# A transformer block on one core: three query projections, the sums of output weights and the first maxima at new places

## The diff under test

The last three query projections (numbers 9 to 11) are no longer computed with the others. Each is cut into four pieces of two matmuls, and one piece follows each of the row tiles 1 to 12; ScalarE copies their results out later, one before and two after the signs of the last layer's weights. The sums of the absolute output weights (four matmuls of 512 columns after every second row tile from 16 on) become eight of 256 columns, one after each row tile from 16 on. The transposed maxima of unit 0 are moved to QS by two DMAs in ScalarE's queue, right behind its copy, in place of SyncE's. SyncE waits for five projections ahead of the loads of KN and KS, and no longer for twelve; KN is moved to another place in the local memory, since the normalised input is still read then. TensorE no longer waits for all twelve copies ahead of the row tiles, and GpSimd's preparation of the second query group waits for the sixth copy only.

```diff
-        rp = Region(xnl_at + 3 * TOK * 4)
+        rp = Region(sgkv_at)
         KN = rp("KN", [P, TOK], F32R)
...
+        WHOLE = 9
...
             sp.dma_start(RAWF[:], A["wf"]).then_inc(sem("wf_loaded"), 16)
-            sp.wait_ge(sem("proj_done"), len(PROJ))
+            sp.wait_ge(sem("proj_done"), len(EARLY))
             load_group(KN, 1, "kn_loaded")
             load_ks()
...
-            sp.wait_ge(sem("mt_done"), 1)
-            load_maxima(0, 0)
             sp.wait_ge(sem("ks_loaded"), KS_SEM)
...
             group_v(0, 0, 0, True)
-            pool.wait_ge(sem("ys_done"), len(PROJ))
+            pool.wait_ge(sem("ys_done"), PROJ.index(("q", 0, 1)) + 1)
             next_q(1)
             group_v(1, 1, 1, True)
             scaled_output()
+            pool.wait_ge(sem("ys_done"), len(PROJ))
...
-                while taken < len(PROJ) and taken < (3, 4, 5, 8, 12)[u]:
+                while taken < len(PROJ) and taken < (3, 4, 5, 8, WHOLE)[u]:
...
             act.activation(RAWO[:], RAWO[:], ACT.Abs).then_inc(sem("abso_done"), 1)
+            take(WHOLE)
             act.wait_ge(sem("wf_loaded"), 16)
             act.activation(SGF[:], RAWF[:], ACT.Sign).then_inc(sem("sgf_done"), 1)
+            for u in range(WHOLE + 1, len(PROJ)):
+                take(u)
...
             maxima(0, 0)
+            act.wait_ge(sem("mt_done"), 1)
+            for a in range(LANES):
+                act.dma_start(f32(QS[LANE * a + SROWS:LANE * a + MROWS, 0]).rearrange("p h (q c) -> p (h q) c", c=P),
+                              MT[MAXT * a:MAXT * a + MAXT, 0]).then_inc(sem("m_first"), 16)
...
-                    def project(u):
+                    def project(u, ks=range(KT)):
...
-                            for k in range(KT):
+                            for k in ks:
...
-                        ins.then_inc(sem("proj_done"), 1)
+                        if KT - 1 in ks:
+                            ins.then_inc(sem("proj_done"), 1)
...
-                    for u in range(3, len(PROJ)):
+                    for u in range(3, WHOLE):
                         project(u)
...
                 if s == 0 and j == 0:
-                    pe.wait_ge(sem("m_loaded"), U * (16 * LANES) + 16 * LANES)
+                    if U == 0:
+                        pe.wait_ge(sem("m_first"), 16 * LANES)
+                    else:
+                        pe.wait_ge(sem("m_loaded"), U * (16 * LANES))
...
-            pe.wait_ge(sem("ys_done"), len(PROJ))
             pe.wait_ge(sem("qs_loaded"), QS_SEM)
             pe.wait_ge(sem("kf_loaded"), KS_SEM)
             for n in range(MAXT + AHEAD):
...
-                if n >= MAXT and n % 2 == 0:
-
-                    k = (n - MAXT) // 2
-                    if k == 0:
-                        pe.wait_ge(sem("abso_done"), 1)
-                    ins = pe.matmul(PS[:, 6], ONES[:], RAWO[:, k], start=(k == 0), stop=(k == KT - 1))
-                    if k == KT - 1:
-                        ins.then_inc(sem("abso_sums"), 1)
-                if n == MAXT + 1:
+                if 1 <= n <= KT * (len(PROJ) - WHOLE):
+                    project(WHOLE + (n - 1) // KT, ((n - 1) % KT,))
+                if n == MAXT:
+                    pe.wait_ge(sem("ys_done"), len(PROJ))
                     maxima(0, 0)
+                    pe.wait_ge(sem("abso_done"), 1)
+                if n >= MAXT:
+                    k, half = (n - MAXT) // 2, (n - MAXT) % 2
+                    cs = slice(DIM // 2 * half, DIM // 2 * half + DIM // 2)
+                    ins = pe.matmul(PS[:, 6, cs], ONES[:], RAWO[:, k, cs], start=(n == MAXT), stop=(k == KT - 1),
+                                    skip_group_check=True)
+            ins.then_inc(sem("abso_sums"), 1)
             pe.wait_ge(sem("mt_done"), 1)
             pe.wait_ge(sem("ks_ones"), 16 * LANES * 3)
             for j in range(REP):
```

More of the change, by code:

```diff
@@ L105, in build @@
         SGQ = keep("SGQ", [P, KT, DIM], F32R)
+        sgkv_at = keep.at
         SGKV = keep("SGKV", [P, KT, 2 * P], F32R)
@@ L159, in build @@
         KF = rp("KF", [P, TOK], F32R)
-        rp = Region(xnl_at + 3 * TOK * 4)
+        rp = Region(sgkv_at)
         KN = rp("KN", [P, TOK], F32R)
-        assert rp.at <= xn_at
+        assert rp.at <= arena
         rp = Region(xnh_at)
@@ L1234, in _ @@
                 if half:
-                    def project(u):
+                    def project(u, ks=range(KT)):
                         kind, c, T = PROJ[u]
                         bank = PBANK[u % 4]
-                        if u >= 4:
+                        if u >= 4 and 0 in ks:
                             pe.wait_ge(sem("ys_done"), u - 3)
```

## The program it belongs to

```python
def bitnet_linear(x, weight, scale_param):
    s = jnp.maximum(jnp.mean(jnp.abs(weight), axis=1), 1e-08)
    binary_w = jnp.sign(weight / s[:, None])
    y = jnp.einsum('bsi,oi->bso', x, binary_w)
    y = y * (s * scale_param)[None, None, :]
    return jnp.nan_to_num(y, nan=0.0, posinf=1000000.0, neginf=-1000000.0)

q = bitnet_linear(hidden_states, q_weight, q_scale)     # 32 heads of 16
k = bitnet_linear(hidden_states, k_weight, k_scale)     # 8 heads, each repeated 4 times
v = bitnet_linear(hidden_states, v_weight, v_scale)
scores = jnp.einsum('bhqd,bhkd->bhqk', q, k) / np.sqrt(HEAD_DIM)
attn = jax.nn.softmax(scores, axis=-1)
out = jnp.einsum('bhqk,bhkd->bhqd', attn, v)
...
return bitnet_linear(out, o_weight, o_scale)

x = x + _L0_attn_ref(_layernorm(x))   # block-masked linear
x = x + _L0_ffn_ref(_layernorm(x))    # gated, 4-bit weights
x = x + _L1_attn_ref(_layernorm(x))   # the attention above
x = x + _L1_ffn_ref(_layernorm(x))    # routed sign linear
```

## Where the time went without the edit

| | before |
|---|---|
| time, median of 3 | 781.61 us |
| profiled execution, time / span | 777.7 us / 775.9 us |
| TensorE busy, mean granted clock | 692.9 us (89%), 0.945 |
| VectorE busy | 614.0 us (79%) |
| ScalarE busy | 394.5 us (51%) |
| GpSimd busy | 169.1 us (22%) |

### Profiler output for the unedited kernel

How to read it: one execution, slowest core, us unless ns; L and a number is a source line. 1 busy time by engine, 2 the same in 40 slices (tenths; PEclk the granted TensorE clock), 3 DMA queues, 4 the chain that set the end, 5 groups by cost and what they waited for, 6 DMA issues and landing times.

```text
span 775.9 us, 10361 instructions
## 1 busy us (share of the span) xinstructions
PE 692.9 (89%) x3658; PEld 411.7 (53%) x3658; DVE 614.0 (79%) x855; ACT 394.5 (51%) x751; POOL 169.1 (22%) x158
## 2 busy tenths in 40 slices
PE   3888999999999989999999999999999988769866
PEld 2667777878788853333333333333333334457654
DVE  6898878346867877799999999999999941799973
ACT  2332232013221350588888888888888877323221
POOL 2443321112301230130110302020200000343442
PEclk9999999999999985799999999999999999876779
DMA  9723333113000379210000010000000000000001
GB/s 300 148 54 93 102 105 105 32 40 96 1 0 1 101 158 116 38 27 22 22 22 22 5 26 15 22 22 22 22 22 23 2 2 1 0 1 0 15 28 67
DMA packets 18655, 36.86 MB, mean 48 GB/s; under 512 B 4369, under 2 KB 5713, under 8 KB 18097
## 3 DMA queue, kind: packets, MB, share of 16 engines
q1 hardware_dynamic: 18608, 36.25, 19.5%
HBM read 23.39 MB, written 2.10 MB: 33 GB/s over the span
## 4 chain that ended last, share of the span: by engine, by line
PE 53%; DVE 24%; ACT 11%; issue 7%; POOL 3%; DMA 1%; POOLq 0%; DVEq 0%
PE PS L1310 15%; PE PS L1297 14%; ACT sb_PR L726 9%; PE PS L1146 4%; PE PS L1148 4%; PE PS L1147 4%; DVE sb_MX L1000 4%; PE PS L1254 2%; PE PS L1278 2%; DVE sb_W2F L876 2%; DVE sb_XN L822 2%; PE PS L1335 2%; PE PS L1336 2%; DVE sb_XE L1081 1%; DVE sb_N L867 1%
## 5 line engine op out<-in xcount | busy, mean ns | idle before, releaser
L1000 DVE TENSOR_REDUCE sb_MX<-PS 128x1 f32<-128x1024 f32 x256 | 301.1, 1218 | 38.9 <-PE PS L1278 38.8
L726 ACT ACTIVATE sb_PR<-PS 128x512 f32<-128x512 f32 x512 | 265.9, 604 | 58.0 <-PE PS L1297 57.2
L1297 PE MATMUL PS<-sb_QS,sb_KS 50*128 50x512 f32 x448 | 161.0, 446 | 17.4 <-ACT sb_PR L726 8.9
L1278 PE MATMUL PS<-sb_KS,sb_QS 48*128 48x512 f32 x448 | 171.8, 462 | 0.5
L1297 PEld LDWEIGHTS PS<-sb_QS,sb_KS 50*128 50x128 f32 x448 | 72.4, 184 | 141.8 <-ACT sb_PR L726 122.5
L1310 PE MATMUL PS<-sb_PR,sb_VS 128*32 128x512 f32 x1024 | 138.1, 611 | 1.2
L1146 PE MATMUL PS<-sb_XNH,sb_WH 128*128 128x512 f32 x176 | 70.1, 398 | 8.0 <-POOL sb_WL L448 5.5
L1278 PEld LDWEIGHTS PS<-sb_KS,sb_QS 48*128 48x128 f32 x448 | 73.6, 184 | 6.5 <-DVE sb_MX L1000 2.7
L1147 PE MATMUL PS<-sb_XNL,sb_WH 128*128 128x512 f32 x176 | 69.0, 392 | 0.0
L1148 PE MATMUL PS<-sb_XNH,sb_WL 128*128 128x512 f32 x176 | 69.0, 392 | 0.0
L1146 PEld LDWEIGHTS PS<-sb_XNH,sb_WH 128*128 128x128 f32 x176 | 33.5, 190 | 17.7 <-POOL sb_WL L448 7.6
(11 more groups left out here) (193 smaller groups left out, 1098.6 us busy)
## 6 DMA issues: line engine op xcount, KB each, us to landing
sb_QS<-sb_QP SPq DMA_DIRECT2D x96, 64.0 KB, 2.2
sb_P<-in_p SPq DMA_DIRECT2D x22, 256.0 KB, 2.8
sb_S<-in_s SPq DMA_DIRECT2D x22, 256.0 KB, 4.1
sb_KS<-sb_KP SPq DMA_DIRECT2D x6, 512.0 KB, 18.2
sb_S<-in_s SPq DMA_DIRECT2D x44, 64.0 KB, 2.5
sb_X<-in_x SPq DMA_DIRECT2D x4, 512.0 KB, 9.1
out<-sb_ZO SPq DMA_DIRECT2D x8, 256.0 KB, 2.0
sb_RAW<-in_wqkv SPq DMA_DIRECT2D x6, 256.0 KB, 5.4
```

The source lines that it names most:

```text
L726: act.activation(PR[:, s % 2, j], PS[:, key_bank(key_turn(U, s, j))], ACT.Exp, scale=float(HD) ** -0.5).then_inc(sem("exp_done"), 1)
L1000: dve.tensor_reduce(MX[:, par, i % LANES, i // LANES:i // LANES + 1], PS[:, b:b + 2], mybir.AxisListType.XY, ALU.max).then_inc(sem("max_do ...
L1278: ins = pe.matmul(PS[:, b + c], QS[at:at + SROWS, slot, j, P * qt:P * qt + P], keys(n // MAXT if isinstance(n, int) else None, g)[at:at + ...
L1297: pe.matmul(PS[:, key_bank(turn)], keys(U, U & (KVH - 1))[at:at + MROWS, P * s:P * s + P], QS[at:at + MROWS, U & (RING - 1), HEAD_AT[j] // ...
```

## Timing with the edit

The kernel now needs 1.5% more time.

The changed kernel takes 790.58 us (median of four runs, 789.69 to 795.22) against 780.41 us before (four runs, 777.03 to 783.42): 1.0149 times the time before, 95% interval 1.0116 to 1.0183. The profiled execution took 789.69 us, its span 787.9 us, 12.0 us more than before. The medians are 10.2 us apart, since the profiled execution of the kernel before, at 777.7 us, was one of its faster ones.

The account below looks back on a forecast made before the run. Two chains, TensorE with VectorE and SyncE's queue, reach the first key scores within 0.1 us; only the first shortens, so the sum is -0.2 us. Likeliest was no change that shows: 781.5 us, between 775.5 and 788.5.

Parts of the forecast that it names:

- The dense projections lose 5.5 us and ScalarE's copy 0.7 us: Ahead of the row tiles: 24 of 56 matmuls and one copy leave; scores start 6 us earlier, some 3 if KF lags.
- SyncE's queue hardly moves: SyncE's loads ahead of the first key scores: the new wait saves about 0.2 us, so attention starts at about 315.4.
- So TensorE only waits longer, sum -0.2 us: Before the first key scores: TensorE's earlier start becomes longer waiting for the ones rows in SyncE's queue; total -0.2 us.
- the row chain: TensorE and VectorE from projections through 24 row tiles to the first key scores; predicted to shorten, 5.5 us plus 0.70 leaving.
- The way to the other side: Row tiles: 1.2 GHz throughout, pieces cost 11 us against 6 saved; attention 8 us late, 790 us; slower by over 1%: 0.15.
- The maxima in another queue no longer stand behind KS: Loads of unit 0's transposed maxima, moved to ScalarE's queue: freed from waiting behind KS, while the ones rows still wait; no size.

## Afterwards

### Why the prediction was wrong

The main cause of the slowdown is that the 24 matmuls of the moved projections, in pieces of two behind each of twelve row tiles, now run where TensorE has its 1.2 GHz clock, and make it the bound of the row tiles (the score matmuls whose maxima VectorE takes). The halved sums of output weights add to it: with them the clock did not come back among the last rows, as it had before. In the dense projections, at 2.4 GHz, a matmul took 0.229 us (12.80 us for 56); between the rows it takes 0.575 us. The change makes 1.0149 times the time before. With the projections put back whole the kernel took 782.6 us (1.0068), with the sums put back alone 784.2 us (1.0061), with both 779.4 us (1.0001). With the whole change kept and the clock held at 2.4 GHz by 45 extra matmuls it took 778.3 us (0.9995).

- *The dense projections lose 5.5 us and ScalarE's copy 0.7 us; the rows start about 3 us earlier, held by the KF loads (keys of the first head).* Right: the first row started 3.3 us earlier (278.06 for 281.34), right behind the landing of KF at 277.93.
- *SyncE's queue hardly moves, and attention cannot start before about 315.4.* Right: the large KS loads (keys of all heads) had landed by 315.13 after the change. With projections and sums put back, TensorE was through with the rows at 312.97 and stood waiting until 316.99 for the ones rows, small loads that SyncE issues behind KS. This is also why the earlier start could win nothing: before the change the key scores began at 315.56, and SyncE came out of its wait for KS at 315.61.
- *So TensorE only waits longer, sum -0.2 us.* This is the step that failed. It put the 24 matmuls between the rows at nothing, and so took the row chain to stay the earlier of the two, though the 0.50 clock was on the table and the prediction itself had priced these matmuls at 11 us by it. There was hardly room for them: before the change TensorE's records already filled 1.81 of the 2.00 us from 286 to 288. The row chain ended 12.7 us later: -3.3 us by the earlier start, +11.1 us in rows 0 to 15 (from 21.3 to 32.4 us up to the negated maxima), and +4.9 us from there to the key scores (from 12.9 to 17.85 us).
- *The way to the other side: the pieces at half clock for twelve rows cost 11 us, attention 8 us late, 790 us.* This is the mechanism that the runs show, but it was given as the strongest rival and not as the likeliest case. That its 790 us met 790.58 is partly luck. Attention started 12.7 us late in the profile and not 8: the earlier start saved 3.3 us and not 6, and the rows behind the maxima lost 4.9 us where the 8 us leave some 3. The medians are only 10.2 us apart, since the profile before is of a faster execution. The time of a matmul in it, 0.46 us, was twice that at full clock; the trace has 0.575. The 11 us for rows 0 to 15 came out all the same (11.1), in part since the dearer pieces filled time in which TensorE had waited for VectorE: a row alone had taken 1.27 us, and its two matmuls take 1.15.
- *The halved sums.* They got no price of their own in the prediction. Put back whole, with the pieces left between the rows, they brought the key scores from 328.3 to 321.8, since the clock then returned among the last rows, as it had before; with half sums it stayed at 0.50 until after the key scores had begun. (The two parts do not add up: pieces put back alone gain 8.8 us at the key scores, sums alone 6.5 us, both 11.2 us, as the ones rows then end the wait.)
- *The maxima in another queue no longer stand behind KS.* Wrong, though it cost nothing here: in the kernel with the extra matmuls they were issued while the KS loads ran, and took 10.33 us to land, at 316.17; SyncE, which waits for the KS loads there, had gone on at 315.74.

The Trainium skill, "TensorE: Matmul & The Clock Gate", section "What's actually happening", says that TensorE's clock is throttled by default and that activity releases it. The traces agree in part: with the 45 extra matmuls TensorE came to the rows at 1.00 without a rest, had five matmuls in a row's 1.56 us, and the clock stayed at 1.00. But 24 us of matmul records without a gap (282 to 306 us after the change, 2.00 us busy in each 2.00) left it at 0.50. The Trainium skill, "Perfetto Trace Analysis", section "Identifying the Most-Contended Engine", says that matmul busy time is no good measure of how close TensorE is to the roofline, the most that the hardware can do. Here the traces bear that out, since the same full busy share stands beside a clock of 0.50 and of 1.00.

For the maxima the Trainium skill, "DMA: Bandwidth & Descriptors", section "Queues, rings and completion order", says that the queues of SyncE and ScalarE are rings on the same DMA engines, and that a semaphore's increment lands only after the earlier writes of its engine, in whichever queue. The 10.33 us agree with it. In the same run the last unit's maxima, as many bytes from SyncE's queue with the DMA engines nearly idle, were issued at 632.51, and no bytes moved after 635.0: at most 2.5 us. No run here loads the maxima from ScalarE's queue without KS beside them.

### What to carry to other kernels

Before matmuls are moved from a dense stretch into the gaps of another engine's loop, read the granted clock of the gaps: here it was 0.50, and each matmul cost 0.575 us there instead of 0.229. Read also how full the engine already is there: TensorE's own two matmuls took 1.15 of a row's 1.27 us, so a piece of two more found no gap to fit into. Then ask whether the chain that is shortened ends alone: an earlier start of 3.3 us could win nothing while a DMA queue ended at the same microsecond. A piece is cheap to move only if the clock holds or the gap fits its price at the low clock.

### What was not expected of the hardware

- A matmul of 512 columns took 0.229 us in the dense projections at the upper clock level, and 0.575 us at the lower one where pairs of a row and of a piece alternate: 2.5 times and not twice as long. The clock is only part of that. With the 45 extra matmuls the same pairs ran at the upper level and took 0.33 us a matmul (0.66 us a pair), so between the levels lies a factor of 1.7, and the step from 0.229 to 0.33 comes with the place between the rows. What that step is made of was not tried.
- In the changed kernel matmul records without a gap from 282 to 306 us, and again from 312 to 328, did not bring the clock back, while before the change it rose at about 311 among rows mixed with whole sums. Why it does not rise among rows mixed with half sums, the same number of columns in all, was left open.
- Adding work made the kernel faster: 45 matmuls without use brought the changed kernel from 1.0149 to 0.9995 of the time before, with the clock at 2.4 GHz through the row tiles.
